# Attention step on TensorE: value product before the query projection

## The chip, the cores and the metric

The kernel runs on one core of a Trainium2 chip. The metric is device time in microseconds (us), the median of repeated executions. A profiled execution also has a span (first to last instruction) and its own time.

## The reference

```python
xn = layernorm(x)                      # x: 4 batches x 512 tokens x 512
q, k, v = xn @ w_q, xn @ w_k, xn @ w_v # 32 query heads, 8 key/value heads, 128 wide
scores = where(causal, q k^T / sqrt(128), -inf)
attn   = softmax(scores) v             # four query heads share a key/value head
y_e    = relu(xn @ W_e + b_e)          # 8 experts, the two of the highest gate are averaged
out    = x + attn @ w_o + mean(y_top1, y_top2)
```

## The kernel before

Every product is computed from float16 halves: a value is split into a high and a low part, and a product is three matmuls (high x high, high x low, low x high). Each engine has its own queue with an order written out by hand; they meet through semaphores. The first third of the time goes to the normalised and transposed input `xt`, the keys and values (kept in DRAM) and the experts. The change touches only the attention behind it.

The attention is 128 steps: 8 groups (key/value heads) x 4 batches x 4 query tiles of 128 tokens. Four steps with the same group and batch are a round. Tile i = 0..3 of a round has keys up to (i + 1) x 128, so its scores and its value product grow with i. Step n works on several steps at once:

- TensorE in step n: `fill_scores(n+2)` (into the banks `sco`), `fill_q(n+7)` (a quarter of the queries of the round that is two ahead; 12 matmuls of 512 columns into `gen` or `outb`), `fill_o(n-1)` (the value product, 6, 9, 12 or 15 matmuls for i = 0 to 3, into `att[(n-1) % 2]`), `fill_out(n-3)` (the output projection, 12 matmuls, `gen` or `outb`).
- VectorE in step n: `mask_rows(n+2)` (adds the causal mask and takes row maxima, L1235, L1241), scale work in some steps (below), `q_low` (L1248), `o_low(n-2)` (L1253), `add_out(n-4)` (L1266), `p_low(n+1)` (low halves of the probabilities, L1275), `inverse_sums(n+2)` (L1295).
- ScalarE: `exps(n+2)` (L832), `q_high` (L841), `o_high(n-1)` (L846), `p_high(n+2)` (L860).
- SyncE's queue: after `p_low` has signalled `p_split`, a transposing DMA (L463) writes the probabilities `pT[i]`, and `fill_o` waits for it (`pt_ready`). It also carries the loads of keys, values and weights.

Before a group's weights w_q and w_o are used, a power of two is found as their scale. The 128 partition maxima are transposed by TensorE (`spread_turn`, L1342), reduced by VectorE (`spread_reduce`, L903, L904, signals `a_diag`), spread again by TensorE (`spread_all`, L1348) and turned into scales by VectorE (`group_q_scales`, L910 to L1177; `group_o_scales`, L910 to L1183; both signal `a_scaled`). Transpose and spread write into unused columns of the bank `att[n % 2]` at the end of steps Q_TURN = 4 and Q_SPREAD = 5 of a group's sixteen for w_q, O_TURN = 12 and O_SPREAD = 13 for w_o. `fill_o` of the next step overwrites this bank, so TensorE waits ahead of it, in steps 5 and 13 for `a_diag`, in steps 6 and 14 for `a_scaled`. This happens for 7 groups (the next group's weights are made ready), not in the last. In steps 5 and 13 the scores are those of tile 3, in steps 6 and 14 those of tile 0.

`fill_q` waits for its bank (`out_added`, `q_ready`), and at a group's first use for its weights. `fill_out` waits for `o_ready` and for `q_ready` of the query projection that used its bank before.

Of the kernel before, what the change touches and what calls it, by code (L numbers as in the profile page):

```python
# [24 lines left out]
def attention_moe(nc, x, w_q, w_k, w_v, w_o, w_gate, b_gate, w_e, b_e, out):  # L25
# [31 lines left out]
    def tile_of(m):  # L57

        return LAST_ORDER[m % QT] if m // QT == NIT - 1 else m % QT
# [23 lines left out]
    def for_q(g):  # L83
        return 5 + 2 * g

    def for_o(g):
        return 6 + 2 * g
# [5 lines left out]
    with ctx:  # L93
# [142 lines left out]
        def q_bank(qi):  # L236
            return work[2 * qi % 3]
# [90 lines left out]
        def q_turn(n):  # L328

            return n + 7 if 0 <= n + 7 < STEPS else None  # L330
# [3 lines left out]
        def is_step(m):  # L334
            return 0 <= m < STEPS
# [6 lines left out]
        def next_group(n):  # L342

            g = n // GROUP + 1
            return (g, n % GROUP) if 0 <= n and g < NKV else (None, None)
# [983 lines left out]
        def _(pe):  # L1329
            def products(dst, pairs):  # L1330
                n = len(pairs)
                for i, (stat, mov) in enumerate(pairs):
                    for m, (a, b) in enumerate(PARTS):
                        ins = pe.matmul(dst, stat(a), mov(b), start=(i == 0 and m == 0),  # L1334
                                        stop=(i == n - 1 and m == len(PARTS) - 1))
                return ins

            def spread_turn(b, bank):

                n = BATCH[b][1]  # L1340
                pe.wait_ge(a_masked, b + 1)
                pe.transpose(turn_at(bank, n), abf[:, 0:n], identb[:, :]).then_inc(a_turned, 1)  # L1342

            def spread_all(b, bank):

                n = BATCH[b][1]
                pe.wait_ge(a_diag, b + 1)
                pe.matmul(spread_at(bank, n), onesb[:, :], diag[:, 0:n], start=True, stop=True).then_inc(a_spread, 1)  # L1348
# [159 lines left out]
            def fill_q(qi):  # L1508
                it, r = qi // R, qi % R
                g, b = it // B, it % B  # L1510
                if b == 0:
                    pe.wait_ge(wq_ready, R * g + r + 1)
                if qi == 0:
                    pe.wait_ge(a_scaled, for_o(0) + 1)
                if qi >= 12:
                    pe.wait_ge(out_added, qi - 11)
                elif qi >= 3:
                    pe.wait_ge(q_ready, qi - 2)
                products(q_bank(qi)[:, :], [(lambda a, k=k: wq[g % 2][:, r, a, k, :],
                                              lambda c, k=k: xt[:, c, k, b * S:(b + 1) * S]) for k in range(KT)]  # L1520
                         ).then_inc(q_filled, 1)

            def fill_scores(m):
                it, i = m // QT, tile_of(m)
                if m % QT == 0:
                    pe.wait_ge(q_ready, R * (it + 1))
                    pe.wait_ge(k_loaded[it % 2], 16 * (it // 2 + 1))
                if m == 0:
                    pe.wait_ge(y_out, NS)
                for u, chunks in enumerate(FILLS[i]):  # L1530
                    f = fill_number(m, u)
                    if f >= 3:
                        pe.wait_ge(s_masked, f - 2)
                    at = 0
                    for c in chunks:
                        w = width(CT * i + c)
                        ins = products(sco[score_bank(f)][:, at:at + w],
                                       [(lambda a: qT[:, it % 2, a, CT * i + c].rearrange("p r q -> p (r q)"),
                                         lambda k: kT[it % 2][:, k, 0:w])])
                        at += w  # L1540
                    ins.then_inc(s_filled, 1)

            def fill_o(m):
                it, i = m // QT, tile_of(m)
                pe.wait_ge(pt_ready[i], 16 * (it + 1))
                if m % QT == 0:
                    pe.wait_ge(v_loaded[it % 2], 16 * (it // 2 + 1))
                    pe.wait_ge(v_stacked[it % 2], 80 * (it // 2 + 1))
                if m >= 2:
                    pe.wait_ge(o_ready, m - 1)  # L1550
                bank, slot = att[m % 2], it % 2
                passes = [(vs[slot][:, j, a, :], pT[i][:, c, :, j, :], 0, CT) for j in range(i) for a, c in PARTS]
                passes += [(vs[slot][:, i, a, :], pT[i][:, c, 2:CT, i, :], 2, CT) for a, c in PARTS]
                passes += [(vstack[slot][:, i, 1, :], pT[i][:, HI, 1, i, :], 1, 2),
                           (vs[slot][:, i, HI, :], pT[i][:, LO, 1, i, :], 1, 2),
                           (vstack[slot][:, i, 0, :], pT[i][:, HI, 0, i, :], 0, 1)]
                for n, (v, p, c0, c1) in enumerate(passes):
                    ins = pe.matmul(bank[:, c0 * P:c1 * P], v, p, start=(n == 0), stop=(n >= len(passes) - 4),  # L1558
                                    skip_group_check=True)
                ins.then_inc(o_filled, 1)  # L1560

            def fill_out(m):
                it, i = m // QT, m % QT
                g = it // B
                pe.wait_ge(o_ready, m + 1)
                if m + 9 < STEPS:
                    pe.wait_ge(q_ready, m + 10)
                else:
                    pe.wait_ge(out_added, m - 2)
                if it % B == 0 and i == 0:  # L1570
                    pe.wait_ge(wo_ready, R * (g + 1))
                products(out_bank(m)[:, :], [(lambda a, r=r: oT[:, i, a, r, :],
                                       lambda c, r=r: wo[g % 2][:, r, c, :]) for r in range(R)]
                         ).then_inc(out_filled, 1)

            for n in range(FIRST_STEP, LAST_STEP + 1):
                if is_step(n + 2):
                    fill_scores(n + 2)
                if q_turn(n) is not None:
                    fill_q(q_turn(n))  # L1580
                g, at = next_group(n)
                if is_step(n - 1):
                    if at == Q_TURN + 1:
                        pe.wait_ge(a_diag, for_q(g) + 1)
                    if at == O_TURN + 1:
                        pe.wait_ge(a_diag, for_o(g) + 1)
                    if at == Q_SPREAD + 1:
                        pe.wait_ge(a_scaled, for_q(g) + 1)
                    if at == O_SPREAD + 1:
                        pe.wait_ge(a_scaled, for_o(g) + 1)  # L1590
                    fill_o(n - 1)
                if is_step(n - 3):
                    fill_out(n - 3)
                if at in (Q_TURN, Q_SPREAD, O_TURN, O_SPREAD):
                    pe.wait_ge(o_ready, n - 1)
                if at in (Q_TURN, O_TURN):
                    spread_turn(for_q(g) if at == Q_TURN else for_o(g), att[n % 2])
                if at in (Q_SPREAD, O_SPREAD):
                    spread_all(for_q(g) if at == Q_SPREAD else for_o(g), att[n % 2])
# [27 lines left out]
```

## Time and profile before

| | |
|---|---|
| median of 3 runs | 1368.33 us (1367.27 to 1368.34) |
| profiled execution, its own time | 1367.37 us |
| its span | 1365.5 us |
| TensorE busy | 1345.2 us, 99% of the span |
| VectorE busy | 1033.2 us, 76% |
| ScalarE busy | 861.2 us, 63% |
| GpSimd busy | 343.0 us, 25% |

In the profile PE is TensorE's matmul stream and PEld its weight loads, DVE is VectorE, ACT is ScalarE, POOL is GpSimd, SPq is SyncE's DMA queue. A line such as L1334 is a line of the kernel; all projections and scores come from the helper `products` at L1334 and are told apart by their tiles: `sco<-` are scores, `gen` or `outb` `<-xt` the query projection, `gen` or `outb` `<-high_half` the output projection, `att<-` at L1558 the value product. The end of a matmul is modelled and overlaps the start of the next, so starts are what is compared.

### The profile page before, as it was taken

Reading aid. Unit: us, or ns where it says so; the run is one execution under the profiler, and the core shown is the slowest. Engines: PE = TensorE matmul, PEld = TensorE weight load, DVE = VectorE, ACT = ScalarE, POOL = GpSimd, SP = SyncE. Lnnn points to the kernel's source line nnn. Section 1 sums busy time; section 2 is a strip of 40 time slices with the busy share of each in tenths; the row PEclk is TensorE's granted clock in tenths of the full one; section 3 lists DMA queues with packets and bytes.
Section 4 is the critical chain, followed back from the end, with each engine's and each line's share of the span. In section 5 each row is a group of like instructions: output and inputs, shape, how many; then the busy total and the mean of one; then the engine's idle time right before and its main releaser. Section 6 shows DMA issues by size and latency. Waiting matters only on the chain.

```text
span 1365.5 us, 23573 instructions
## 1 busy us (share of the span) xinstructions
PE 1345.2 (99%) x7881; PEld 690.5 (51%) x7881; DVE 1033.2 (76%) x3068; ACT 861.2 (63%) x2063; POOL 343.0 (25%) x309
## 2 busy tenths in 40 slices
PE   8999999999999999999999999999999999999998
PEld 3554445554455555554555455554555555555544
DVE  7678633334889878898879897879778787887775
ACT  5562535555776767676766767666767676767673
POOL 3155623321042503151214232232303030303000
PEclk9999999999999999999999999999999999999999
DMA  7885356652667666575657575657565555655568
GB/s 248 264 283 185 101 167 212 201 172 58 139 136 142 143 130 133 117 165 120 149 107 158 122 161 99 156 101 161 107 147 111 120 115 121 130 118 100 112 110 216
DMA packets 428118, 199.22 MB, mean 146 GB/s; under 512 B 369184, under 2 KB 385568, under 8 KB 427872
## 3 DMA queue, kind: packets, MB, share of 16 engines
q1 hardware_dynamic: 422320, 179.11, 56.6%
q0 software_dynamic: 5680, 18.62, 4.7%
q8 instruction: 65, 1.06, 0.3%
q14 instruction: 53, 0.43, 0.1%
HBM read 78.40 MB, written 35.39 MB: 83 GB/s over the span
## 4 chain that ended last, share of the span: by engine, by line
PE 86%; DVE 10%; DMA 2%; ACT 1%; issue 1%; SPq 0%; DVEq 0%
PE gen L1334 29%; PE sco L1334 22%; PE outb L1334 14%; PE att L1558 12%; PE sco L1363 4%; DVE low_half L1275 3%; DVE high_half L1235 2%; PE gen L1363 2%; DMA low_half<-low_half 1%; DVE half_max L1166 1%; PE att L1423 1%; DVE acc L1266 1%; DVE low_half L1253 1%; DVE low_half L1248 1%; DMA high_half<-in_L_attn_w_v_dram 1%; ACT high_half L832 1%
## 5 line engine op out<-in xcount | busy, mean ns | idle before, releaser
L832 ACT ACTIVATE high_half<-high_half,negmax,score_scale 128x160 f32<-128x160 f32 (+15 forms) x512 | 307.2, 601 | 192.7 <-DVE negmax L1241 192.6
L1235 DVE CUSTOM_DVE_ANT_0 high_half<-sco,causal 128x160 f32<-128x160 f32 (+15 forms) x512 | 197.7, 438 | 156.5 <-PE sco L1334 155.8
L860 ACT ACTIVATE low_half<-high_half,rinv 128x160 f16<-128x160 f32 (+15 forms) x512 | 224.7, 510 | 101.7 <-DVE rinv L1295 100.0
L1275 DVE SCALAR_TENSOR_TENSOR low_half<-high_half,rinv,low_half 128x32 f16<-128x32 f32 (+12 forms) x608 | 276.5, 520 | 0.0
L1334 PE MATMUL gen<-xt,high_half 128*128 128x512 f16 x1116 | 255.9, 379 | 0.0
L541 POOL TENSOR_SCALAR high_half<-high_half,cscale 128x512 f32<-128x512 f32 x64 | 100.1, 1564 | 554.2 <-ACT high_half L804 282.0
L1334 PE MATMUL gen<-high_half,low_half 128*128 128x512 f16 x1020 | 233.9, 379 | 0.5 <-issue 0.5
L1558 PE MATMUL att<-low_half,high_half 128*128 128x512 f16 (+2 forms) x1344 | 208.6, 303 | 2.8 <-DMA low_half<-low_half 2.8
L1334 PE MATMUL sco<-high_half,low_half 128*128 128x32 f16 (+15 forms) x1536 | 201.6, 279 | 5.6 <-DVE rowmax L1235 5.5
L1558 PEld LDWEIGHTS att<-low_half,high_half 128*128 128x128 f16 x1344 | 125.8, 98 | 105.7 <-DMA low_half<-low_half 4.2
L1334 PEld LDWEIGHTS gen<-xt,high_half 128*128 128x128 f16 x1116 | 108.1, 98 | 118.8
L1334 PEld LDWEIGHTS sco<-high_half,low_half 128*128 128x128 f16 x1536 | 121.0, 98 | 79.9 <-DVE rowmax L1235 13.6
L1334 PEld LDWEIGHTS gen<-high_half,low_half 128*128 128x128 f16 x1020 | 96.3, 98 | 101.1 <-issue 0.6
L1334 PE MATMUL outb<-high_half,low_half 128*128 128x512 f16 x516 | 118.4, 379 | 1.2 <-DVE low_half L1248 1.2
L1334 PE MATMUL outb<-xt,high_half 128*128 128x512 f16 x516 | 118.4, 379 | 0.0
L1334 PE MATMUL sco<-low_half,high_half 128*128 x468 | 107.2, 379 | 0.7 <-issue 0.7
L832 ACT ACTIVATION_READ_ACCUMULATOR high_half<-high_half,negmax,score_scale 128x1 f32 x512 | 95.5, 187 | 0.0
L846 ACT ACTIVATE low_half<-att 128x512 f16<-128x512 f32 x128 | 75.2, 588 | 31.9 <-PE att L1558 30.7
L1253 DVE TENSOR_TENSOR low_half<-att,low_half 128x512 f16<-128x512 f32 x128 | 87.1, 680 | 3.6 <-ACT low_half L846 3.6
L1159 DVE SCALAR_TENSOR_TENSOR high_half<-sco,cundo,high_half 128x512 f32<-128x512 f32 x39 | 29.3, 751 | 76.2 <-PE sco L1334 71.5
L1334 PEld LDWEIGHTS outb<-xt,high_half 128*128 128x128 f16 x516 | 50.1, 98 | 55.0
L544 POOL TENSOR_TENSOR high_half<-high_half 128x512 f16<-128x512 f32 x64 | 74.4, 1163 | 5.3
(159 smaller groups left out, 1434.8 us busy)
## 6 DMA issues: line engine op xcount, KB each, us to landing
yrows<-high_half SPq DMA_DIRECT2D x39, 256.0 KB, 2.8
vrows<-high_half SPq DMA_DIRECT2D x32, 256.0 KB, 3.3
krows<-high_half SPq DMA_DIRECT2D x32, 256.0 KB, 2.2
high_half<-in_L_attn_w_q_dram SPq DMA_DIRECT2D x32, 256.0 KB, 3.6
high_half<-krows SPq DMA_DIRECT2D x32, 256.0 KB, 3.2
high_half<-vrows SPq DMA_DIRECT2D x32, 256.0 KB, 3.4
high_half<-in_L_attn_w_o_dram SPq DMA_DIRECT2D x32, 256.0 KB, 3.5
low_half<-in_L_ffn_W_e_dram SPq DMA_DIRECT2D x6, 1024.0 KB, 7.4
```

Source lines behind the costliest of these rows:

```text
L541: pool.tensor_scalar(src, src, cscale[:, col:col + 1], None, ALU.mult).then_inc(pool_chain, 1)
L544: pool.tensor_tensor(low, src, high, ALU.subtract).then_inc(ready, 1)
L832: last = act.activation(row, row, ACT.Exp, bias=negmax[:, i, c:c + 1], scale=score_scale[:, (it // B) % 2:(it // B) % 2 + 1], accum_out=ro ...
L846: act.activation(oT[:, m % QT, HI].rearrange("p r (c q) -> p c r q", c=CT), att[m % 2][:, :].rearrange("p (c r q) -> p c r q", c=CT, r=R), ...
L860: last = act.activation(ps_split[i][:, HI, c, 0:w], pr[i][:, at:at + w], ACT.Copy, scale=rinv[:, i, c:c + 1])
L1159: dve.scalar_tensor_tensor(out=y[:, i % RING, :], in0=ybank[i % RING][:, :], scalar=cundo[:, bass.ds(e + WE[0], 1)], in1=be[:, bass.ds(e, ...
L1235: ins = dve.tensor_tensor_reduce(pr[i][:, a:a + w], sco[score_bank(f)][:, at:at + w], causal[:, S - w:S], 1.0, LOWEST, ALU.add, ALU.max, r ...
L1253: dve.tensor_tensor(oT[:, m % QT, LO].rearrange("p r (c q) -> p c r q", c=CT), att[m % 2][:, :].rearrange("p (c r q) -> p c r q", c=CT, r= ...
L1275: return dve.scalar_tensor_tensor(out=dst, in0=pr[i][:, at + src:at + src + n], scalar=rinv[:, i, c:c + 1], in1=p[:, HI, c, src:src + n], ...
L1334: ins = pe.matmul(dst, stat(a), mov(b), start=(i == 0 and m == 0), stop=(i == n - 1 and m == len(PARTS) - 1))
L1363: ins = pe.matmul(bank[:, :], xt[:, x, k, t0:t0 + P], wv[half][:, k, y, :], start=(k == 0 and m == 0), stop=(k == KT - 1 and m == len(PART ...
L1558: ins = pe.matmul(bank[:, c0 * P:c1 * P], v, p, start=(n == 0), stop=(n >= len(passes) - 4), skip_group_check=True)
```

## The change

In TensorE's loop over the steps, the query projection is issued behind the value product of the same step, where it was issued ahead of it. Nothing else is changed; the other engines' queues stay as they are.

```diff
             for n in range(FIRST_STEP, LAST_STEP + 1):
                 if is_step(n + 2):
                     fill_scores(n + 2)
-                if q_turn(n) is not None:
-                    fill_q(q_turn(n))
                 g, at = next_group(n)
                 if is_step(n - 1):
                     if at == Q_TURN + 1:
                         pe.wait_ge(a_diag, for_q(g) + 1)
                     if at == O_TURN + 1:
                         pe.wait_ge(a_diag, for_o(g) + 1)
                     if at == Q_SPREAD + 1:
                         pe.wait_ge(a_scaled, for_q(g) + 1)
                     if at == O_SPREAD + 1:
                         pe.wait_ge(a_scaled, for_o(g) + 1)
                     fill_o(n - 1)
+                if q_turn(n) is not None:
+                    fill_q(q_turn(n))
                 if is_step(n - 3):
                     fill_out(n - 3)
```

## Rows read from the trace of the kernel before

**Rows 1.** The page: span, busy time of the engines, chain that ended last.

```profile
span 1365.5 us, 23573 instructions
PE 1345.2 (99%) x7881; PEld 690.5 (51%) x7881; DVE 1033.2 (76%) x3068; ACT 861.2 (63%) x2063; POOL 343.0 (25%) x309
...
PE 86%; DVE 10%; DMA 2%; ACT 1%; issue 1%; SPq 0%; DVEq 0%
```

**Rows 2.** TensorE's waits: engine, line, releaser, us in total, times, longest.

```profile
PE sco L1334 <- DVE rowmax L1235: 5.5, 7, 1.3
```

**Rows 3.** Stretches of eight steps: length, busy time by engine, clock, DMA.

```profile
894.47:960.45 65.98, 64.79 (x376) 33.55 (x375) 59.01 (x172) 44.14 (x117) 21.70 (x17) 1.00 0.64 135
...
1025.08:1089.70 64.62, 64.62 (x376) 33.58 (x375) 52.27 (x172) 44.19 (x117) 10.88 (x8) 1.00 0.60 122
```

**Rows 4.** Timeline of a step Q_TURN+1: start us, us, instruction, idle before.

```profile
631.42 0.59 DVE L1235 CUSTOM_DVE_ANT_0 high_half<-sco,causal 128x416 f32<-128x416 f32 x1 [2.52 <-PE sco L1334]
...
632.93 2.75 PE L1334 MATMUL gen<-xt,high_half 128*128 128x512 f16 x12
...
634.31 0.22 DVE L904 TENSOR_SCALAR diag<-identb,amx 128x1 bf16<-128x1 bf16 x1
...
635.52 0.66 PE L1558 MATMUL att<-low_half,high_half 128*128 128x256 f16 x6
```

**Rows 5.** Timeline of the step behind it, Q_SPREAD+1.

```profile
639.09 2.75 PE L1334 MATMUL gen<-xt,high_half 128*128 128x512 f16 x12
...
639.40 0.19 DVE L1235 CUSTOM_DVE_ANT_0 high_half<-sco,causal 128x32 f32<-128x32 f32 x1 [0.73 <-PE sco L1334]
...
641.20 0.15 DVE L1177 TENSOR_SCALAR neg_score_scale<-score_scale 128x1 f32<-128x1 f32 x1
```

**Rows 6.** Timeline of a step O_SPREAD+1, and the three lines' instructions, attention only.

```profile
1223.72 2.54 PE L1334 MATMUL gen<-xt,high_half 128*128 128x512 f16 x11
...
1225.58 0.21 DVE L1183 TENSOR_SCALAR out_scale<-cpow 128x1 f32<-128x1 f32 x1
...
L904 DVE TENSOR_SCALAR diag<-identb,amx x14: 216/216/217, 372.9 to 1218.9; 128x1 bf16<-128x1 bf16 x14
...
L1177 DVE TENSOR_SCALAR neg_score_scale<-score_scale x7: 153/153/156, 379.8 to 1161.2; 128x1 f32<-128x1 f32 x7
...
L1183 DVE TENSOR_SCALAR out_scale<-cpow x7: 214/214/215, 445.5 to 1225.6; 128x1 f32<-128x1 f32 x7
```

**Rows 7.** Timeline of step 3: value product of tile 2, VectorE, output projection.

```profile
354.18 1.96 PE L1558 MATMUL att<-low_half,high_half 128*128 128x512 f16 x12 [0.34 <-DMA low_half<-low_half]
...
355.85 0.69 DVE L1248 TENSOR_TENSOR low_half<-gen,low_half 128x512 f16<-128x512 f32 x1
...
356.64 2.53 PE L1334 MATMUL gen<-high_half,low_half 128*128 128x512 f16 x11 [0.50 <-issue]
```

**Rows 8.** Transposing DMAs: landing of all 128; one of tile 2, and TensorE then.

```profile
DMA to landing us min/median/max: 3.0/4.3/7.4
...
L463 SPq DMA_TRANSPOSE low_half<-low_half x1: 3620/3620/3620, 931.9 to 931.9; - x1
...
DMA to landing us min/median/max: 7.1/7.1/7.1
...
938.81 2.75 PE L1334 MATMUL outb<-xt,high_half 128*128 128x512 f16 x12
```

**Rows 9.** Timeline of ScalarE: query copy in tile 2's step, next step's exponentials.

```profile
626.41 0.57 ACT L841 ACTIVATE low_half<-outb 128x512 f16<-128x512 f32 x1
...
634.13 0.73 ACT L832 ACTIVATE high_half<-high_half,negmax,score_scale 128x416 f32<-128x416 f32 x1 [3.23 <-DVE negmax L1241]
```

**Rows 10.** TensorE's start; a wait near the end; the stretch with its clock.

```profile
2.80 7.04 PE L1431 MATMUL gen<-ident 128*128 128x512 f16 x20 [2.80 <-POOL ident L516]
...
1339.75 1.96 PE L1558 MATMUL att<-low_half,high_half 128*128 128x512 f16 x12 [1.13 <-DMA low_half<-low_half]
...
1330.00:1340.00 10.00, 8.29 (x60) 4.54 (x58) 8.33 (x34) 8.30 (x22) 0.00 (x0) 1.00 0.83 168
```

## Prediction

> **What bounds the kernel now.** I read the page's busy shares and its chain first, then TensorE's own waits, then the table of stretches, and last the timeline round the steps that the diff touches. TensorE is busy for 1345.2 of 1365.5 us and carries 86% of the chain that ended last [rows 1]. Its longest wait in the attention is 5.5 us in all, on the row maxima of VectorE [rows 2]. The stretches say it more sharply: eight attention steps took 64.62 us, in all of which TensorE was busy; eight others, 65.98 us with 64.79 busy [rows 3]. So in the attention the time is TensorE's work plus whatever it stands still, one for one. A reorder of its queue removes no work. It can only remove stand-still, of which little is left, or make some.
>
> **What the change does, step by step.** Matmuls, loads and DMAs stay the same in number and kind. In steps n = 1 to 120 `fill_o(n-1)` moves ahead of `fill_q(n+7)`. (Ahead of n = 1 there is no value product, behind n = 120 no query projection.) The value product is thus due 2.6 us earlier after the scores: query projection and value product start 632.93 and 635.52 [rows 4]. The output projection starts where it did.
>
> *The waits for the weights' scales.* In four steps of sixteen the value product is preceded by a wait on VectorE, as it overwrites the bank in which a transpose or a spread of the maxima lies. VectorE reads that bank only behind `mask_rows(n+2)`, and that works on the scores just made. So the wait can't end before the scores are masked, and the query projection was what TensorE did meanwhile. In 7 groups these are 28 waits: 14 end with L904, 7 with L1177, 7 with L1183 [rows 6].
>
> - At Q_TURN+1 and O_TURN+1 the scores were done and the query projection started at 632.93; L904 ended at 634.31 + 0.22 = 634.53, and the value product started at 635.52, 0.99 later: fully covered. Without the cover TensorE stands for 634.53 - 632.93 = 1.60 us [rows 4]. In all 14 instances the distance is 1.60 or 1.61.
> - At Q_SPREAD+1 the projection started at 639.09 and L1177 ended at 641.20 + 0.15 = 641.35: 2.26 us [rows 5]. All 7 lie between 2.25 and 2.27.
> - At O_SPREAD+1, 1223.72 against 1225.58 + 0.21 = 1225.79: 2.07 us [rows 6]. All 7 lie at 2.06 or 2.07.
>
> The distances are this even because VectorE waits for the scores at both places: it stood 2.52 us before its first mask [rows 4] and 0.73 us before the one at 639.40 [rows 5]. A stall therefore moves VectorE with TensorE and is not won back by the next one. Sum: 14 x 1.60 + 7 x 2.26 + 7 x 2.07 = 22.4 + 15.8 + 14.5 = 52.7 us.
>
> *Starting again after a wait.* Behind the waiting instruction stand the value product, the query projection, the output projection and the next scores; VectorE's next masks and ScalarE's copies wait for those. Rows give the restart: L1248 ended at 355.85 + 0.69 = 356.54 and the matmul it held began at 356.64, 0.10 us later [rows 7]. Bounds: nothing, and 0.3 us, three times this row, since up to four more waits stand behind the first one. I take 0.1: 28 x 0.1 = 2.8 us. The Trainium skill says (TensorE: Matmul & The Clock Gate, Step-by-step: what each phase is for) that TensorE can pull a weight load ahead of running matmuls; in a stall there are none to hide it, and by its formula for a load of 128 columns, an estimated 107 ns each, the sum would be 3.0 us more.
>
> *The transposed probabilities.* The value product also waits for the transposing DMA, issued when VectorE has finished the split. That time stays, while the need comes 2.6 us sooner. The slowest landing of all 128 was 7.4 us [rows 8]. Only the third query tile of a round is near: its split is done one step ahead of use, and the next scores (the second tile's) are short. The worst in the steady part was issued at 931.9, landed 7.1 later at 939.0, and the query projection that the value product now replaces started at 938.81: 0.2 us late [rows 8]. Three others lie between 0.0 and 0.1 us late, with VectorE's restart 0.8 us for the four together. The remaining third tiles have 0.9 us or more to spare, the other tiles more again. After Q_SPREAD+1 and O_SPREAD+1 the need for it comes later by the stalls, so half of these rounds gain slack.
>
> *The first round.* There the third tile already arrived late: its value product started at 354.18 after a wait for the DMA, and the output projection at 356.64, held by L1248 [rows 7]. The query projection, done before it so far, now comes behind the value product, and the output projection at 354.18 + 1.8 + 2.6 = 358.6 in place of 356.64: 1.9 us more (1.8 is the row's 1.96 less the 0.16 by which groups overlap: the query projection of 632.93 has 2.75 and its follower comes 2.59 later [rows 4]).
>
> *ScalarE and the copy of the queries.* Its order stays q_high before o_high, so a later projection holds both. In three of four steps its exponentials end after the projection does. In the third tile's, q_high began at 626.41 [rows 9] and would now wait until about 628.0, when the value product used to end; the copies and the scaling of probabilities behind it slip by a few tenths. Covered: the exponentials of the next step stood idle 3.23 us before they started [rows 9]. Priced at nothing; without the cover it would be 0.3 us in 30 rounds, 9 us. The bank handed from query to output projection is read by `q_low` behind `mask_rows`, as before.
>
> *Gains.* The earlier value product lets nothing on TensorE start sooner. The only stand-still it could remove is the wait on row maxima, 5.5 us at most [rows 2], and mostly in steps without these waits. I take nothing and keep 5.5 as the bound.
>
> Sum: 52.7 + 2.8 + 0.8 + 1.9 = 58.2 us. The profiled execution took 1367.37 us (span 1365.5 plus 1.9 around it), 0.96 under the median of the runs and inside their spread. So 1367.4 + 58.2 = 1425.6, near enough 1426 for a median.
>
> **The rivals.**
> 1. *My forecast, about 1426: 28 uncovered waits.* Chance 0.78.
> 2. *The transposes become a wait as well.* Landings near 7 us are those with weight loads queued just ahead; if the later timing puts most of the 30 third tiles there, each about 1 us late, it adds up to 30 us: 1440 to 1456. Against it: most have slack, and the stalls give more. 0.10.
> 3. *The clock falls in the new stalls.* The granted clock was 1.00 in a stretch with a wait of 1.13 us on a transpose [rows 10], but no attention wait reaches 2.3 us. At the start, behind 2.80 us idle, 20 matmuls of 512 columns took 7.04 us [rows 10]; at the spacing of 2.59 us for twelve [rows 4] they would take some 4.5, so 2.5 us were lost, a sign of the 1.2 GHz level. Once for each pair of stalls that is 14 x 2.5 = 35 us: 1461; after each stall, 1496. The Trainium skill (TensorE: Matmul & The Clock Gate, HAM oscillation) warns that repeated waits can throttle TensorE again and again; the rows of the attention, at 1.00 [rows 3], speak against it as yet. 0.04.
> 4. *Less than forecast: part of the stall is paid back*, because a rested VectorE would no longer be late for the scores behind it: up to 5.5 us back, and the restart free: 1417. That VectorE waits at both places speaks against more. 0.05.
> 5. *Not slower.* Value product and masks go side by side and VectorE's reading of the bank is done in time. It decides where L904 and the scales end before the scores do, and they end 1.6 to 2.3 us after; with all 5.5 us regained this is 1362 to 1368. 0.03, split 0.01 faster and 0.02 same.
>
> **How the numbers follow.** The time is rival 1's. The low end is rival 4's, 1417. For the high end: restart at 0.3 us adds 5.6, ScalarE's 9 us uncovered gives 1441; I stop at 1440, which also takes in the milder form of rival 2. Outside remain the rest of rivals 2, 3 and 5, about 0.12. A measurement of this kernel tells 0.2%, 2.7 us, from no change: faster 0.01, same 0.02, slower 0.97.
>
> **What the profile after would show.** TensorE's busy time unchanged and its span some 58 us longer. Among its waits new ones by VectorE's L904 (14 times, about 1.7 us), L1177 (7 times, 2.4) and L1183 (7 times, 2.2), named on the value product's matmuls. A half group with two waits lasts 64.6 + 3.8 = 68.5 us, or 68.7 with the query scales. ScalarE waits for the query projection in the third tile's steps. A wait for the transposes beyond 3 us in all would speak for rival 2, a granted clock under 1.00 for rival 3. I would be wrong if VectorE did the reduction ahead of the masks, or if TensorE had other work between the scores and that wait.

## The result and the profile after

The changed kernel takes 1437.62 us (median of 5 runs, 1432.47 to 1439.95); the kernel before took 1368.34 us beside it (1367.27 to 1370.67). The ratio is 1.0495, interval [1.0475, 1.0514]: 5% slower, 69 us. The profiled execution took 1432.47 us with a span of 1430.6, which is 65.1 us more than the span of before.

The page after (span, busy time, chain), against [rows 1]:

```profile
span 1430.6 us, 23573 instructions
...
PE 1360.4 (95%) x7881; PEld 692.5 (48%) x7881; DVE 1022.4 (71%) x3068; ACT 862.8 (60%) x2063; POOL 343.7 (24%) x309
...
PE 82%; DVE 13%; DMA 3%; issue 1%; ACT 0%; SPq 0%; DVEq 0%
```

TensorE executes the same 7881 matmuls and is busy 15.2 us longer, though a reorder adds no work: 10 us of that are the half clock below, and an estimated 28 x 0.16 = 4.5 us are the modelled ends of the matmuls, which now reach into a wait. The chain now goes through VectorE for 13%. TensorE's own waits say where (engine, line, releaser, us in total, times, longest), against [rows 2]:

```profile
PE att L1558 <- DVE diag L904: 20.9, 14, 1.5
PE att L1558 <- DVE neg_score_scale L1177: 15.1, 7, 2.2
PE att L1558 <- DVE out_scale L1183: 13.7, 7, 2.0
PE sco L1334 <- DVE rowmax L1235: 5.2, 6, 1.5
PE att L1558 <- DMA low_half<-low_half: 3.5, 4, 1.5
```

Three new lines, 14 + 7 + 7 waits, all on the value product. They read a little short, since a matmul's modelled end reaches past the moment at which the next could start. So the starts are compared, here at the first pair of one group, against [rows 4, 5]:

```profile
650.11 2.52 PE L1334 MATMUL sco<-high_half,low_half 128*128 128x416 f16 x12
...
653.85 0.22 DVE L904 TENSOR_SCALAR diag<-identb,amx 128x1 bf16<-128x1 bf16 x1
...
654.12 0.67 PE L1558 MATMUL att<-low_half,high_half 128*128 128x256 f16 x6 [1.49 <-DVE diag L904]
...
659.84 0.62 PE L1334 MATMUL sco<-high_half,low_half 128*128 128x32 f16 x12
...
662.61 1.50 PE L1558 MATMUL att<-low_half,high_half 128*128 128x512 f16 x9 [2.15 <-DVE neg_score_scale L1177]
663.90 4.30 PE L1334 MATMUL gen<-xt,high_half 128*128 128x512 f16 x12
668.03 0.81 PE L1334 MATMUL gen<-high_half,low_half 128*128 128x512 f16 x3
```

The same two scores before and, last, those of a step O_SPREAD+1; then, of the changed kernel, such a step's scores and value product:

```profile
630.57 2.52 PE L1334 MATMUL sco<-high_half,low_half 128*128 128x416 f16 x12
...
638.63 0.62 PE L1334 MATMUL sco<-high_half,low_half 128*128 128x32 f16 x12
...
1223.27 0.62 PE L1334 MATMUL sco<-high_half,low_half 128*128 128x32 f16 x12
```

```profile
1286.35 0.62 PE L1334 MATMUL sco<-high_half,low_half 128*128 128x32 f16 x12
1288.93 1.32 PE L1558 MATMUL att<-low_half,high_half 128*128 128x512 f16 x9 [1.96 <-DVE out_scale L1183]
```

L904 ends at 654.07 and the value product begins 0.05 later. Before, the work behind the scores followed their start by 2.36 us (630.57 to 632.93), now by 4.01: 1.65 us lost. At Q_SPREAD+1 it is 2.77 (659.84 to 662.61) in place of 0.46 (638.63 to 639.09): 2.31 lost. At O_SPREAD+1 it is 2.58 (1286.35 to 1288.93) in place of 0.45 (1223.27 to 1223.72): 2.13 lost.

The rows at 663.90 and 668.03 show the second loss. Twelve matmuls of 512 columns last 4.13 us (663.90 to 668.03) where [rows 4] had 2.59. The stretches show the granted clock (the column behind the busy times):

```profile
664.00:667.00 3.00, 3.00 (x9) 1.08 (x8) 3.00 (x8) 0.00 (x0) 0.00 (x0) 0.50 0.00 0
669.00:672.00 3.00, 3.00 (x23) 1.91 (x21) 0.53 (x3) 2.53 (x7) 0.98 (x1) 1.00 1.16 216
```

It is 0.50, the 1.2 GHz level, and back at 1.00 shortly after. In stretches of 1 us over the whole attention this occurs six times, each behind a wait on L1177 or L1183, three times each, never behind L904 alone. One costs 1.7 us: 4.13 - 2.59 = 1.54 in the query projection and 1.29 - 1.14 = 0.15 in the value product before it (before, 641.68 to 642.82).

The account of the 65.1 us: 14 x 1.65 + 7 x 2.31 + 7 x 2.13 = 54.2 us of standing, 6 x 1.7 = 10 us of half clock, under 1 us of everything else. It is for the profiled execution, the fastest of the five; the median is 5 us longer.

### The profile page after: what moved, and what is told of

It reads as the page before. It is cut to its first block, busy times and chain, and to the rows that moved or that the text cites. A ratio compares the mean times of both kernels' runs of the same rounds, so it can differ in the third digit from the quotient of the medians.

```text
span 1430.6 us, 23573 instructions
## 1 busy us (share of the span) xinstructions
PE 1360.4 (95%) x7881; PEld 692.5 (48%) x7881; DVE 1022.4 (71%) x3068; ACT 862.8 (60%) x2063; POOL 343.7 (24%) x309
## 3 DMA queue, kind: packets, MB, share of 16 engines
q1 hardware_dynamic: 422320, 179.11, 54.2%
## 4 chain that ended last, share of the span: by engine, by line
PE 82%; DVE 13%; DMA 3%; issue 1%; ACT 0%; SPq 0%; DVEq 0%
PE gen L1334 28%; PE sco L1334 19%; PE outb L1334 14%; PE att L1558 12%; DVE high_half L1235 5%; PE sco L1363 4%; DVE low_half L1275 3%; PE gen L1363 1%; DMA low_half<-low_half 1%; DVE negmax L1241 1%; PE att L1423 1%; DVE acc L1266 1%; DVE half_max L1166 1%; DVE low_half L1253 1%; DVE low_half L1248 1%
## 5 line engine op out<-in xcount | busy, mean ns | idle before, releaser
L1558 PE MATMUL att<-low_half,high_half 128*128 128x512 f16 (+2 forms) x1344 | 211.6, 306 | 53.3 <-DVE diag L904 20.9
L1334 PEld LDWEIGHTS gen<-high_half,low_half 128*128 128x128 f16 x1020 | 99.6, 98 | 119.2 <-issue 0.2
L1334 PE MATMUL outb<-xt,high_half 128*128 128x512 f16 x516 | 123.9, 392 | 0.0
L841 ACT ACTIVATE low_half<-gen 128x512 f16<-128x512 f32 x85 | 50.3, 592 | 78.7 <-PE gen L1334 77.8
L1334 PEld LDWEIGHTS outb<-high_half,low_half 128*128 128x128 f16 x516 | 50.3, 98 | 61.6 <-issue 1.4
```

Of the source, the lines that this page charges most:

```text
L841: act.activation(qT[:, it % 2, HI, :, r, :], q_bank(qi)[:, :].rearrange("p (c q) -> p c q", q=CH), ACT.Copy).then_inc(q_hi, 1)
```

## The experiments

Theory A: the loss is the 28 waits that the query projection used to cover, and the clock that falls behind some of them. Theory B: the new order costs by itself, because every value product needs its transposed probabilities sooner and every query copy comes later. Ratios are to the kernel before, timed beside each run.

**New order in all steps but the waiting ones.**

```diff
+                q_first = at in (Q_TURN + 1, Q_SPREAD + 1, O_TURN + 1, O_SPREAD + 1)
+                if q_first and q_turn(n) is not None:
+                    fill_q(q_turn(n))
...
-                if q_turn(n) is not None:
+                if not q_first and q_turn(n) is not None:
                     fill_q(q_turn(n))
```

> The changed kernel, but in the four waiting steps of a group (Q_TURN+1, Q_SPREAD+1, O_TURN+1, O_SPREAD+1) the query projection stands ahead of the value product again; 92 of 120 steps keep the new order. Theory A (the time is lost in the 28 uncovered waits on VectorE and in the clock that falls behind them): all of it returns, 1367 to 1371 us, no wait of the value product on L904, L1177 or L1183, granted clock 1.00. Theory B (the new order itself costs, through transposes needed 2.6 us earlier and a query copy that holds ScalarE in every step): a part stays that grows with the steps in new order, 1380 us or more, with waits on the transposes or on q_low.

Measured: 1369.3 us, ratio 1.0002 [0.9993, 1.0011]. Ninety-two steps in the new order cost nothing. Theory B is out as an explanation of the loss.

**New order in the waiting steps alone** (the condition turned round: `at not in`).

> The kernel before, with the new order in the 28 waiting steps alone. Theory A: the whole loss, 1432 to 1440 us as in the changed kernel, with 14 waits of about 1.65 us, 7 of 2.3 and 7 of 2.1, and the clock at 0.99. Theory B: near the kernel before, under 1400 us, as 92 of 120 steps have their old order.

Measured: 1434.12 us, ratio 1.0468 [1.0454, 1.0482], an interval that overlaps that of the changed kernel: the whole loss. Its profile has the same waits as the changed kernel (20.9, 15.1 and 13.8 us) and four stretches at half clock in place of six.

**Behind the transposes alone, and behind the spreads alone** (the condition with two of the four steps).

> The kernel before, with the new order in the 14 steps behind a transpose alone (wait on L904). Theory A with additive waits: 14 x 1.65 = 23 us more, 1391 us. Theory A with a clock that falls only behind two stalls in a row, or a longer one: granted clock 1.00, so nothing beyond the 23 us. If instead each stall can lower the clock, some of the 3.5 us stretches at half clock appear here too and the time is 1395 or more.

> The kernel before, with the new order in the 14 steps behind a spread alone (waits on L1177 and L1183). Additive waits: 7 x 2.32 + 7 x 2.13 = 31 us more, 1399 us. If the clock falls because two stalls follow each other: 1399 and a granted clock of 1.00. If the stall of over 2 us does it by itself: a clock of 0.99 and up to 10 us more, 1402 to 1410. The sum of this gain and that of the run with the transposes' steps, against the 69 us of the changed kernel, gives what only the pair costs.

Measured: 1393.9 us, ratio 1.0177 [1.0164, 1.0191], 24 us more, for the first; no stretch at half clock in the attention. 1417.44 us, ratio 1.0358 [1.0336, 1.0380], 49 us more, for the second, where the waits add up to 7 x 2.31 + 7 x 2.13 = 31. Its waits, and two stretches behind one of them:

```profile
PE att L1558 <- DVE neg_score_scale L1177: 15.1, 7, 2.2
PE att L1558 <- DVE out_scale L1183: 13.8, 7, 2.0
...
1203.00:1204.50 1.50, 1.50 (x9) 0.92 (x7) 1.50 (x6) 0.19 (x2) 0.00 (x0) 0.50 0.61 115
...
1206.00:1210.00 4.00, 4.00 (x23) 1.92 (x21) 0.36 (x2) 2.64 (x8) 0.00 (x0) 1.00 0.71 134
```

The clock fell eight times here, more often than in the changed kernel, without any stall in the step before. So it doesn't need two stalls in a row; in the attention the waits of 2.0 and 2.2 us do it alone, those of 1.5 us don't. Eight falls at 1.7 us are 14 us on top of the 31. The two parts are not additive: 24 + 49 = 73 us against 68 by the ratio of the changed kernel. Two falls more than in the changed kernel are 3.4 us of the difference.

**The stalls filled with work that is thrown away**, in the changed kernel and in the run with the scale steps alone.

```diff
+            KEEP = {Q_TURN + 1: 7, Q_SPREAD + 1: 10, O_TURN + 1: 7, O_SPREAD + 1: 9}
...
+                if at in KEEP and q_turn(n) is not None:
+                    if q_turn(n) >= 12:
+                        pe.wait_ge(out_added, q_turn(n) - 11)
+                    for _ in range(KEEP[at]):
+                        pe.matmul(q_bank(q_turn(n))[:, :], ident[:, :],
+                                  ident[:, :].unsqueeze(1).broadcast_to([P, 4, P]), start=True, stop=True)
```

> The changed kernel, with added work that is thrown away: in the waiting steps 7, 10, 7 and 9 matmuls of 512 columns (identity by identity) into the bank that the query projection overwrites later, issued behind the scores, ahead of the wait. They take 1.5, 2.2, 1.5 and 1.9 us, so the stalls are filled but not shortened. Theory A, in which the clock's fall is a cost of its own beside the stalls: 14 x 1.65 + 7 x 2.32 + 7 x 2.13 = 54 us stay, the clock is 1.00, and the kernel takes 1422 to 1426, 12 to 15 us less than the changed kernel though TensorE does more. Rival: the clock's fall costs nothing that counts and the loss is all waiting: 1437, unchanged.

> The run with the new order in the scale steps alone took 48 us more where its waits add up to 31. This one fills its stalls with 10 and 9 matmuls that are thrown away. If the missing 17 us are the clock's: the stalls of 31 us stay and the rest goes, 1400 us, granted clock 1.00. If they are anything else (a step that runs late behind a stall): 1417 unchanged.

Measured: 1425.98 us, ratio 1.0413 [1.0397, 1.0428], and 1401.94 us, ratio 1.0230 [1.0216, 1.0244]. Neither has a stretch at half clock in the attention. The waits are as long as without the added work (the value product starts 4.01, 2.77 and 2.58 us behind the scores in the first), so they were filled and not shortened. Doing more, TensorE finishes sooner: 0.82% or 11 us in the first, 1.28% or 17.5 us in the second. That is the clock's share, and what is left, 56 and 32 us, is the standing. The page of the first shows the added work:

```profile
span 1423.5 us, 24035 instructions
PE 1400.1 (98%) x8112; PEld 710.7 (50%) x8112; DVE 1022.6 (72%) x3068; ACT 862.9 (61%) x2063; POOL 344.1 (24%) x309
```

TensorE is 98% busy again, and the kernel is 4% slower than before: a busy share can't tell useful work from waiting that is dressed up.

**VectorE reads the bank ahead of the masks**, in the changed kernel and in the kernel before.

```diff
             for n in range(FIRST_STEP, LAST_STEP + 2):
-                if is_step(n + 2):
-                    mask_rows(n + 2)
                 g, at = next_group(n)
...
                 if at == O_SCALE:
                     group_o_scales(g, att[(n - 1) % 2])
+                if is_step(n + 2):
+                    mask_rows(n + 2)
```

> The changed kernel, with VectorE's queue changed too: in the waiting steps its reading of the bank (reduction and diagonal, or the scales) stands ahead of the masks of that step. Theory A: the bank is read while TensorE does the scores, the waits all but vanish (the scales' chain of 1.2 us may outlast the short scores of tile 0 by some tenths, 14 times, 0 to 8 us), 1367 to 1378 us, clock 1.00. Theory B (the new order costs by itself): 1380 or more.

> The kernel before, with VectorE's reading of the bank ahead of the masks, TensorE's order as it was. Nothing on TensorE waited for it, so theory A expects no change, 1367 to 1370 us. The masks of the waiting steps come up to 0.5 us later in the steps of tile 3 and tile 0; if that reaches TensorE, some us more (1370 to 1375).

Measured: 1379.96 us, ratio 1.0078 [1.0064, 1.0091], and 1370.2 us, ratio 1.0000 [0.9991, 1.0010]. In the changed kernel 59 of the 69 us come back with TensorE's order untouched, so the loss was the order of VectorE's queue as seen from TensorE's. The 10 us that stay are slightly more than the 8 expected at most. They are the chain of scale instructions, which outlasts tile 0's short scores; by the starts the value product comes 1.31 and 1.12 us behind them in place of 0.46 and 0.45, which is 10.6 us in 14 steps:

```profile
PE att L1558 <- DVE neg_score_scale L1177: 4.8, 7, 0.7
...
PE att L1558 <- DVE out_scale L1183: 3.5, 7, 0.5
```

**Release behind the one instruction that reads the bank** (added to the run above).

```diff
                 link(dve.tensor_copy(cpow[:, cols], spread_at(bank, n)))
+                read_at[b] = chain[0]
...
                     if at == Q_SPREAD + 1:
-                        pe.wait_ge(a_scaled, for_q(g) + 1)
+                        pe.wait_ge(dve_chain, read_at[for_q(g)])
```

> The run with the reading ahead of the masks kept 10 us of the loss, with waits of 4.8 and 3.5 us on the last instruction of the scale chain. The bank is read by the first of the five or six instructions alone (L910). Here the value product waits for that one. Theory A: the waits go, and all steps are in the new order with nothing left to pay: 1368 to 1373 us. Theory B (the new order costs by itself): the 10 us stay.

Measured: 1368.57 us, ratio 0.9999 [0.9989, 1.0009]. All 120 steps are in the new order and nothing is lost. TensorE's longest waits there are old ones (lines count three higher in this kernel):

```profile
PE att L1561 <- DMA low_half<-low_half: 4.1, 5, 1.3
PE sco L1337 <- DVE rowmax L1238: 4.0, 6, 1.2
```

**The wait on the row maxima itself**, which [rows 2] left as the largest in the attention.

```diff
                 if is_step(n - 4):
                     add_out(n - 4)
+                if at == Q_MAX + 1:
+                    group_max(g, WQ[g], 0, 1)
+                    spread_mask(for_q(g))
...
-                if at == Q_MAX:
-                    group_max(g, WQ[g], 0, 1)
-                    spread_mask(for_q(g))
```

(and the same for O_MAX.)

> The kernel before with one edit on VectorE: the second half of the weights' maximum and the three small instructions behind it (2.0 us) move from the end of steps 3 and 11 to the next step, behind the masks and the output's addition. TensorE's waits for the row maxima, 5.5 us in 7 times, come mostly in steps 4 and 12, where the masks start late because of this work. If so they go: 1364 to 1367 us. If they come from VectorE's slower instructions beside GpSimd instead, no change: 1368 to 1370.

> The new order with the reading of the bank ahead of the masks, the release behind the copy, and the maximum behind the masks: both edits together. Theory A: equal to the kernel before with the latter edit alone, 1364 to 1368 us. If the new order has a cost of its own it is above that run by more than 0.2%.

Measured: 1364.08 us, ratio 0.9957 [0.9943, 0.9970], for the kernel before with this edit, and 1365.57 us, ratio 0.9966 [0.9952, 0.9979], with the new order and all of VectorE's edits. The first is faster than both kernels of this study, by 0.4% and 5%. In its profile the wait is all but gone:

```profile
PE sco L1334 <- DVE rowmax L1235: 0.4, 2, 0.2
```

The two intervals overlap, so the new order has no measurable cost or gain here either.

## Why the prediction was right, and where it was not

It said 1426 us, range 1417 to 1440; measured 1437.62. The direction and the main term held, 12 us were missing. Step by step:

- *TensorE bounds the attention, and standing still counts one for one.* Shown: 14 x 1.65 = 23 us of waits alone cost 24 us, 54 us of them without the clock's falls 56, 31 us of them 32, the 10.6 us that the reading ahead of the masks left 10, and none cost nothing.
- *The waits for the scales*, 52.7 us, and *starting again*, 0.1 us each: together 55.5 forecast, 54.2 measured. The restart was 0.05 to 0.06 us, so the sum for it was 1.5 us and not 2.8, and nothing is left for the 3.0 us of weight loads that the prediction had estimated beside it. Waits, their number and their releasers were those named; the view shows them 0.2 us shorter than the prediction said it would. By the run that reads ahead of the masks, the reason (VectorE reads the bank behind the masks) is shown.
- *The clock* was the step that failed. It was given as a rival with 4 in 100, at 35 us or more, on the ground that the granted clock was 1.00 in the attention and near a wait of 1.13 us. But no row of before had a wait of 2 us between matmuls at full clock, so the rows bore on the short stalls alone. It fell in six of 14 scale steps, at 1.7 us each: 10 us in the profiled run and 11 by the filled stalls. The price of 2.5 us, taken from the start of the kernel, was half as high again as the 1.7 measured, and the number expected, all or none, was wrong too. Nor did that row show a fall of the granted clock: over its 20 matmuls the stretch stands at 1.00, and what made them slow is open. The sum held the clock at nothing, so TensorE's busy time was also said to stay unchanged. The Trainium skill's warning (TensorE: Matmul & The Clock Gate, HAM oscillation) is that repeated waits of TensorE can throttle it again and again. The trace shows this here, but at shorter waits than the 3 to 5 us of the example there: at 2.0 to 2.2 us, and in six cases of 14. The row of the start, kernel before:

```profile
2.80:9.84 7.04, 7.04 (x20) 2.52 (x20) 4.01 (x11) 1.87 (x4) 3.25 (x12) 1.00 0.91 324
```

- *The transposed probabilities*, 0.8 us: nothing in the steady part (the four waits for them lie at 352.5 and from 1398 on), though landings were later than in [rows 8]:

```profile
DMA to landing us min/median/max: 3.0/5.5/8.0
```

- *The first round*, 1.9 us: mis-sized. The transpose landed sooner this time and the output projection starts at 356.91 against 356.64 in [rows 7], 0.3 us later:

```profile
352.52 1.96 PE L1558 MATMUL att<-low_half,high_half 128*128 128x512 f16 x12 [1.09 <-DMA low_half<-low_half]
354.32 2.75 PE L1334 MATMUL outb<-xt,high_half 128*128 128x512 f16 x12
356.91 2.32 PE L1334 MATMUL gen<-high_half,low_half 128*128 128x512 f16 x10
```

- *ScalarE*: priced rightly at nothing, but for a wrong count. It was said to wait for the query projection in the third tile's steps; it does so 81 times, for 124 us:

```profile
ACT low_half L841 <- PE gen L1334: 77.8, 54, 4.7
ACT low_half L841 <- PE outb L1334: 46.0, 27, 4.7
```

  That this is free is shown by the two kernels in the new order that match the kernel before.
- *Rival 2* (transposes), *rival 4* (paid back) and *rival 5* (not slower) are refuted: the transposes' waits of 3.5 us are 0.7 above before, and the wait on row maxima is 5.2 in place of 5.5. The prediction had named more than 3 us of waits for the transposes as a sign of rival 2; with 2.8 us of them in the kernel before, that mark was too low to tell anything.
- The profiled execution was the fastest of the five. The others show a granted clock of 0.989 to 0.992 over the span, it 0.993. More falls of the clock would explain most of their 3 to 7 us (0.004 of 1438 us is an estimated 6 us); only the profiled one has a trace, so this is argued.
- Some of the spread is older than the change. Ahead of the attention, at about 212 us, TensorE waits for VectorE's L898 in every kernel, and 0.65 us more behind the one small matmul that this releases. In ten of the thirteen profiled executions the first wait was 1.2 to 3.9 us and the clock fell there, for 3.4 us or, in two of them, twice that. In the other three, those of the kernel before and the changed kernel among them, it was 0.6 to 1.1 and the clock did not fall. The 65.1 us are free of this. The shortest such wait with a fall (run with the filled stalls), and the clock behind it:

```profile
212.43 0.22 PE L1342 MATMUL gen<-identb,abf 128*1 128x128 bf16 x1 [1.18 <-DVE abf L898]
...
213.50:217.00 3.50, 3.50 (x10) 1.33 (x10) 0.33 (x1) 0.64 (x2) 0.00 (x0) 0.52 0.60 208
```

Open is what decides which of the long stalls lets the clock fall: six and four of 14 with both kinds of stall, eight of 14 with the long ones alone.

## What to carry to other kernels

Before an instruction is moved up a queue, look at every wait that moves with it and ask what its releaser is itself waiting for: here VectorE's read stood behind masks on scores that TensorE had only just made, so the query projection was the only cover, and 28 short waits cost 4%. Where such a wait must stand early, move the read up the other engine's queue and release behind the instruction that reads, not behind the end of its chain. And where TensorE gets new stalls, price the clock apart from the standing, for each length of stall; if the trace has none as long, it can't vouch for the clock.

## What the runs showed of the hardware

- Waits of TensorE of 2.0 to 2.2 us, between stretches of full work, brought the granted clock to 0.50 in six of 14 cases of the changed kernel and in eight of 14 where only these waits were made; each fall held for 3.3 to 3.5 us and cost 1.7. Waits of 1.5 us brought it down in none of 14 in each of the three kernels that had them (the changed one, the waiting steps alone, and the transposes' steps alone). Two waits close together, 1.2 and 0.65 us with one small matmul between them, did bring it down once; 1.1 and 0.65 us did not.
- Matmuls whose results are thrown away, in the place of those waits, kept the clock at 1.00 and made the kernel 11 and 17.5 us faster than standing did.
- From the end of the instruction waited for to the start of the matmul it held, 0.05 to 0.06 us passed, though up to four more waits stood behind the first.
